# First layer's expert tiles: rows rounded up to 64 slots, two halves per tile, 40 tiles for 48

**Trace summary.** One profiled execution on the slowest core, in us unless ns is written; L12 is line 12 of the kernel. 1 busy time (PEld: TensorE's weight loads), 2 busy tenths in 40 slices (PEclk: granted clock), 3 DMA queues, 4 the chain that ended last, 5 costly groups with the idle time before them and its releaser, 6 DMA issues. The chain is left out here.

```text
span 1094.7 us, 20943 instructions
## 1 busy us (share of the span) xinstructions
PE 781.3 (71%) x6206; PEld 522.2 (48%) x6207; DVE 752.2 (69%) x2444; ACT 559.4 (51%) x1471; POOL 481.7 (44%) x591
## 2 busy tenths in 40 slices
PE   2698888888862866730578887756339999999950
PEld 1233333333251655520235454435228999999940
DVE  7988888887169212257747777735977888888868
ACT  2046666667522433334368888842126565566522
POOL 5634444430022777753203232212245666667634
PEclk9769999999785899985779999978559999999985
DMA  7857777651043333352000000004922222222339
GB/s 247 180 113 158 136 144 132 131 118 18 1 165 87 96 103 102 102 156 85 7 16 23 16 17 15 2 1 155 419 72 68 89 88 91 91 86 91 90 121 306
DMA packets 107032, 113.26 MB, mean 103 GB/s; under 512 B 10704, under 2 KB 97632, under 8 KB 106208
## 3 DMA queue, kind: packets, MB, share of 16 engines
q1 hardware_dynamic: 91056, 76.46, 26.0%
q0 software_dynamic: 12288, 33.57, 10.0%
q10 hardware_dynamic: 3616, 2.36, 0.9%
HBM read 76.12 MB, written 36.24 MB: 103 GB/s over the span
## 5 line engine op out<-in xcount | busy, mean ns | idle before, releaser
L495 ACT ACTIVATE a_E<-a_psB 128x512 f32<-128x512 f32 x256 | 145.6, 597 | 87.7 <-PE a_psB L685 76.0
L550 DVE TENSOR_REDUCE a_nm<-a_psA 128x2 f32<-128x512 f32 x256 | 165.7, 686 | 30.1 <-PE a_psA L655 29.1
L1884 PE MATMUL L_t_psG<-L_t_xT,L_t_wtile 128*128 128x128 f32 x1280 | 159.4, 278 | 1.7 <-ACT L_t_xT L1674 1.7
L1884 PEld LDWEIGHTS L_t_psG<-L_t_xT,L_t_wtile 128*128 128x128 f32 x1280 | 153.9, 193 | 12.6 <-issue 10.6
L1644 POOL DMA_INDIRECT L_results<-L_t_y,L_target x128 | 127.2, 994 | 72.3 <-DVE L_t_y L1813 51.5
L1638 POOL DMA_INDIRECT L_t_x<-L_normed,L_source x128 | 124.4, 972 | 58.0 <-PE L_t_psX L1872 27.8
L685 PE MATMUL a_psB<-a_qstk,a_kstk 60*128 60x256 bf16 x512 | 95.1, 284 | 19.1 <-ACT a_E L495 17.1
L655 PE MATMUL a_psA<-a_kstk,a_qstk 60*128 60x256 bf16 x512 | 99.7, 294 | 3.4 <-DMA a_kstk<-a_stack 2.3
L961 ACT ACTIVATE a_E<-a_S,a_nmax 128x128 f32<-128x128 f32 x256 | 98.7, 391 | 0.0
L1701 ACT ACTIVATE L_t_wtile<-L_wup 128x1024 f32 x80 | 83.5, 1045 | 22.0 <-issue 12.7
L701 PE MATMUL a_psND<-a_E,a_vpad 128*32 128x256 f32 x1024 | 85.9, 410 | 9.8 <-issue 9.2
(11 more groups left out here) (247 smaller groups left out, 1697.2 us busy)
## 6 DMA issues: line engine op xcount, KB each, us to landing
L_t_rows<-L_results SPq DMA_DIRECT2D x24, 512.0 KB, 4.8
a_stack<-a_hi SPq DMA_DIRECT2D x32, 192.0 KB, 2.6
a_qstk<-a_stack SPq DMA_DIRECT2D x32, 192.0 KB
a_kstk<-a_stack SPq DMA_DIRECT2D x32, 192.0 KB
a_stack<-a_mid SPq DMA_DIRECT2D x32, 128.0 KB, 2.6
L_normed<-L_r_xn SPq DMA_DIRECT2D x2, 2048.0 KB, 8.5
L_wdown<-in_L_down SPq DMA_DIRECT2D x1, 4096.0 KB, 35.0
L_wup<-in_L_up SPq DMA_DIRECT2D x1, 3072.0 KB, 17.2
```

What stands on the lines that cost most here:

```text
L495: nc.scalar.activation(E[:, c % 8], psB[c % 2][:], ACT.Exp, scale=SCALE0).then_inc(b_exp, 1)
L550: nc.vector.tensor_reduce(nm[:, v, tt, 4 * k + e:4 * k + e + 3:2], score_bank(b, c)[:], AX.X, ALU.max, negate=True).then_inc(a_max, 1)
L1884: last = nc.tensor.matmul(psG[b.u][:, f * P:f * P + P], wtile[:, b.u % 2, k, f * P:f * P + P], xT[:, b.u % 2, k, :], start=(k == 0), stop= ...
```

**Starting point.**

| | us |
|---|---|
| median of 3 runs | 1092.7 (1089.59 to 1093.67) |
| the profiled execution's own time | 1096.41 |
| its span in the trace | 1094.7 |
| first layer's tile loop, first gather begins | 354.24 |
| first layer's tile loop, last scatter ends | 480.14 |

**Computes.**

```python
scores = jnp.einsum('btd,de->bte', x, router_w)
probs = jax.nn.softmax(scores, axis=-1)
routing_weights, routing_idx = jax.lax.top_k(probs, 2)
routing_weights = routing_weights / jnp.sum(routing_weights, axis=-1, keepdims=True)
combine = jnp.einsum('btk,btke->bte', routing_weights, one_hot(routing_idx, 16))
g = jnp.einsum('btd,edf->ebtf', x, gate_w)      # 256 -> 96
u = jnp.einsum('btd,edf->ebtf', x, up_w)        # 256 -> 96
h = jax.nn.silu(g) * u
expert_out = jnp.einsum('ebtf,efd->ebtd', h, down_w)   # 96 -> 256
out = jnp.einsum('ebtd,bte->btd', expert_out, combine)
```

**Modification.** An expert's rows are rounded up to 64 slots (a run); a tile of 128 rows holds two runs, which may belong to two experts. The first layer has 79 runs at most, in 40 tiles; the second layer keeps runs of 128 and 80 tiles. TensorE multiplies each half of a tile by its own expert's weights, on 64 columns of the array. The weights of the second half are first copied to a buffer of their own, by ScalarE (up, 128x384) and VectorE (down, 96x256), so both engines now load expert numbers too.

```diff
-        most = (NB * TOK * top - NE) // TOK + NE
-        self.tiles = most + most % 2
+        self.parts, self.run = parts, P // parts
+        most = (NB * TOK * top - NE) // self.run + NE
+        self.tiles = -(-most // (U * parts)) * U
+        self.runs = self.tiles * parts
...
-            step(nc.vector.tensor_tensor(past[:], tile_no[:].unsqueeze(2).broadcast_to([1, NT, NE]),
-                                         src[0:1, :].unsqueeze(1).broadcast_to([1, NT, NE]), ALU.is_ge))
-            step(nc.vector.tensor_reduce(tile_sum[:], past[:], AX.X, ALU.add))
+            step(nc.vector.tensor_tensor(past[:], run_no[:].unsqueeze(2).broadcast_to([1, NRUN, NE]),
+                                         src[0:1, :].unsqueeze(1).broadcast_to([1, NRUN, NE]), ALU.is_ge))
+            step(nc.vector.tensor_reduce(run_sum[:], past[:], AX.X, ALU.add))
...
+        wup1 = m.sb("wup1", [P, 2, KT, 2 * F]) if PARTS > 1 else None
+        wdown1 = m.sb("wdown1", [HP, U, HT, D]) if PARTS > 1 else None
...
+            def copy_up1(b, e):
+                if not known_first(b, 2):
+                    act.wait_ge(up_done, b.after(1, -1))
+                nc.scalar.activation(wup1[:, b.u % 2], cfg.wup[:, bass.ds(e, 1)].rearrange("p o k f -> p (o k) f"), ACT.Copy)\
+                    .then_inc(up1_copied, 1)
...
-                def step(b):
+                def step(b, experts):
                     evacuate_y(b)
                     if not b.ahead(1).known_past(NT):
                         evacuate_h(b.ahead(1))
...
                     if not b.ahead(3).known_past(NT):
                         sigmoid(b.ahead(3))
+                    if not b.ahead(4).known_past(NT):
+                        copy_up1(b.ahead(4), experts[b.u + 4])
...
+            def copy_down1(b, e):
+                if not known_first(b, U):
+                    dve.wait_ge(down_done, b.after(1, FREE + 1 - U))
+                nc.vector.tensor_copy(wdown1[:, b.u], cfg.wdown[:, bass.ds(e, 1)].rearrange("p o k d -> p (o k) d"))\
+                    .then_inc(down1_copied, 1)
...
                         hidden(b.ahead(3))
+                        copy_down1(b.ahead(3), experts[b.u + 3])
...
+                if PARTS > 1:
+                    pe.wait_ge(up1_copied, b.after(1, 1))
...
-                    last = nc.tensor.matmul(psG[b.u], xT[:, b.u % 2, k, :], cfg.wup[:, bass.ds(e, 1), k, :],
-                                            start=(k == 0), stop=(k == KT - 1))
+                    for i in range(PARTS):
+                        r = slice(RUN * i, RUN * i + RUN)
+                        last = nc.tensor.matmul(psG[b.u][r], xT[:, b.u % 2, k, r], 
+                                                wup1[:, b.u % 2, k, :] if i else cfg.wup[:, bass.ds(e[i], 1), k, :],
+                                                start=(k == 0), stop=(k == KT - 1), skip_group_check=True)
...
-                    last = nc.tensor.matmul(psY[v][:], hidden, cfg.wdown[:, bass.ds(e, 1), k, :],
-                                            start=(k == 0), stop=(k == HT - 1))
+                    for i in range(PARTS):
+                        r = slice(RUN * i, RUN * i + RUN)
+                        last = nc.tensor.matmul(psY[v][r], hidden[:, r],
+                                                wdown1[:, b.u, k, :] if i else cfg.wdown[:, bass.ds(e[i], 1), k, :],
+                                                start=(k == 0), stop=(k == HT - 1), skip_group_check=True)
...
-        first = Experts("L0_", top=2, width=96, gate=2)
+        first = Experts("L0_", top=2, width=96, gate=2, parts=2)
```

More of the change, by code:

```diff
@@ L1286, with __init__, experts_of @@
 class Experts:
-    def __init__(self, name, top, width, gate, alpha=1.0, limit=None, biased=False):
+    def __init__(self, name, top, width, gate, alpha=1.0, limit=None, biased=False, parts=1):
         self.name, self.top, self.width, self.gate = name, top, width, gate
         self.alpha, self.limit, self.biased = alpha, limit, biased
-        most = (NB * TOK * top - NE) // TOK + NE
-        self.tiles = most + most % 2
+        self.parts, self.run = parts, P // parts
+        most = (NB * TOK * top - NE) // self.run + NE
+        self.tiles = -(-most // (U * parts)) * U
+        self.runs = self.tiles * parts
         self.hidden_tiles = -(-width // P)
         self.hidden_rows = width // self.hidden_tiles
-    def experts_of(self, nc, engine, t, n=U):
+    def experts_of(self, nc, engine, t, n=U, part=None):
+        runs = self.run_expert[0:1, bass.ds(t * U, n), :].rearrange("o t p -> o (t p)") if part is None else \
+            self.run_expert[0:1, bass.ds(t * U, n), part]
         return nc.values_load_multi_w_load_instructions(
-            self.tile_expert[0:1, bass.ds(t * U, n)], engines=[engine], min_val=0, max_val=NE - 1,
+            runs, engines=[engine], min_val=0, max_val=NE - 1,
             skip_runtime_bounds_check_because="route() makes them from counts and clamps them to NE - 1")[1]
@@ L1325, in experts @@
         cfg.weight = m.sb("weight", [P, NB, NE])
-        cfg.tile_expert = m.sb("tile_expert", [1, cfg.tiles], I32)
+        cfg.run_expert = m.sb("run_expert", [1, cfg.tiles, cfg.parts], I32)
         cfg.weights_loaded, cfg.loads = m.sem("weights_loaded"), 64 if cfg.biased else 32
@@ L1335, in route @@
 def route(nc, a, keep, cfg):
-    K, F, NT, KT = cfg.top, cfg.width, cfg.tiles, D // P
+    K, F, NT, KT, RUN, NRUN = cfg.top, cfg.width, cfg.tiles, D // P, cfg.run, cfg.runs
     TOKENS = NB * TOK
@@ L1352, in route @@
         total, rtotal = m.sb("total", [P, NB]), m.sb("rtotal", [P, NB])
-        tiles_of = m.sb("tiles_of", [P, NE])
+        runs_of = m.sb("runs_of", [P, NE])
         sums = m.sb("sums", [P, 2, NE])
@@ L1356, in route @@
         slot, top_slot, weight = cfg.slot, cfg.top_slot, cfg.weight
-        tile_no, past = m.sb("tile_no", [1, NT]), m.sb("past", [1, NT, NE])
-        tile_sum = m.sb("tile_sum", [1, NT])
+        run_no, past = m.sb("run_no", [1, NRUN]), m.sb("past", [1, NRUN, NE])
+        run_sum = m.sb("run_sum", [1, NRUN])
         psT = [m.psum(f"psT{i}", [P, KT, P]) for i in range(2)]
@@ L1399, in _ @@
             layernorm_gpsimd(nc, pool, veps, rstd, minus_half, s_const, s_veps, s_rstd)
-            for dst, pattern, base, step in ((row_no, [[1, P]], 1, 0), (tile_nos, [[1, NT]], 0, 0), (tile_no, [[1, NT]], 0, 0),
+            for dst, pattern, base, step in ((row_no, [[1, P]], 1, 0), (tile_nos, [[1, NT]], 0, 0), (run_no, [[1, NRUN]], 0, 0),
                                              (block_nos, [[P, NB], [NB * P, K]], 0, 0),
@@ L1514, in _ @@
             dve.wait_ge(counted, 1)
[L1515 to L1519, removed]
+            step(nc.vector.tensor_scalar(runs_of[:], psC[:], 1.0 / RUN, (RUN - 1.0) / RUN - 0.5 + 0.5 / RUN, ALU.mult, ALU.add))
+            step(nc.vector.tensor_scalar(runs_of[:], runs_of[:], ROUND, None, ALU.add))
+            step(nc.vector.tensor_scalar(runs_of[:], runs_of[:], ROUND, None, ALU.subtract))
+            src = runs_of[:]
             for i in range(4):
@@ L1524, in _ @@
                 src = dst
-            step(nc.vector.tensor_tensor(first_row[:], src, tiles_of[:], ALU.subtract))
-            step(nc.vector.tensor_scalar(first_row[:], first_row[:], float(P), 1.0, ALU.mult, ALU.add))
+            step(nc.vector.tensor_tensor(first_row[:], src, runs_of[:], ALU.subtract))
+            step(nc.vector.tensor_scalar(first_row[:], first_row[:], float(RUN), 1.0, ALU.mult, ALU.add))
             dve.wait_ge(ranked, 1)
@@ L1547, in _ @@
                 last.then_inc(marked, 1)
-            step(nc.vector.tensor_tensor(past[:], tile_no[:].unsqueeze(2).broadcast_to([1, NT, NE]),
-                                         src[0:1, :].unsqueeze(1).broadcast_to([1, NT, NE]), ALU.is_ge))
-            step(nc.vector.tensor_reduce(tile_sum[:], past[:], AX.X, ALU.add))
-            nc.vector.tensor_scalar(cfg.tile_expert[:], tile_sum[:], NE - 1.0, None, ALU.min)
+            step(nc.vector.tensor_tensor(past[:], run_no[:].unsqueeze(2).broadcast_to([1, NRUN, NE]),
+                                         src[0:1, :].unsqueeze(1).broadcast_to([1, NRUN, NE]), ALU.is_ge))
+            step(nc.vector.tensor_reduce(run_sum[:], past[:], AX.X, ALU.add))
+            nc.vector.tensor_scalar(cfg.run_expert[:].rearrange("o t p -> o (t p)"), run_sum[:], NE - 1.0, None, ALU.min)
             dve.wait_ge(marks_used, NB)
@@ L1576, in run_tiles @@
     F, K, NT, KT, HT, HP = cfg.width, cfg.top, cfg.tiles, D // P, cfg.hidden_tiles, cfg.hidden_rows
+    PARTS, RUN = cfg.parts, cfg.run
     with ExitStack() as ctx:
@@ L1601, in run_tiles @@
             "h_T hT_ready down_done y_ready y_free g_biased share_step w_copied")
+        up1_copied, down1_copied = m.sems("up1_copied down1_copied")
         joined = Combine(nc, m, keep, cfg, out)
@@ L1610, in run_tiles, with every_tile @@
         block = ctx.enter_context(nc.Block())
-        def every_tile(engine, body, experts=None):
```

(41 more changed lines are left out.)

**Forecast.** The prediction took GpSimd's gathers and scatters in the first layer's tile loop as the bound: 20.5 us saved less 2.2 us added gives 18.3 us, so 1074.4 us, range 1069 to 1085.

**Effect.** New time over old: 0.9923, so faster.

| | before | with the change |
|---|---|---|
| median | 1091.52 us (20 runs, 1087.82 to 1103.48) | 1086.68 us (20 runs, 1077.8 to 1106.25) |
| ratio | | 0.9923 (95%: 0.9895 to 0.9951) |
| ratio, timed again on another chip (10 runs) | | 0.9974 (0.9938 to 1.001) |
| profiled execution, own time and span | 1096.41 and 1094.7 us | 1092.65 and 1090.7 us |

The ratio leaves out executions in a slower state of the chip, which the medians include. The gain is between nothing and 1%, where 18.3 us (1.7%) were forecast. Spans of two single executions say little here: the first gather of the tile loop came between 350.97 and 364.69 us in the eight traces of this study, though the change alters hardly anything ahead of it. So what follows reads the tile loop, from the start of the first gather to the end of the last scatter.

What follows compares the result with a forecast made beforehand.

Steps and rivals of the forecast that it cites:

- That GpSimd paced the tile loop before: First layer's tile loop: GpSimd's gather and scatter set 2.57 us from one gather to the next; other engines wait.
- That eight tiles fewer take 20.5 us off: First layer's tile loop: 8 of 48 tiles go, so 16 indirect transfers of 1.28 us, 20.5 us off the path.
- That ScalarE's copy of the second halves' up weights fits into its idle time: First layer's tile loop: ScalarE's added copy, estimated at 0.57 us, fits its 1.55 us idle before each y.
- That halves of the columns run side by side: TensorE in the tile loop: twice as many matmuls, each on half the columns, should run in parallel.
- That TensorE's time per tile hardly grows: TensorE in the tile loop: its time per tile hardly grows, as the halves should run side by side.
- The rival by which the halves don't overlap and the kernel takes 1117 us: TensorE in the tile loop: halves add 0.63 us (up) and about 0.43 us (down), giving 3.63 us a tile; slower, chance 0.05.
- the 0.43 us for the down projection: TensorE, tile loop: extra time per tile for "down" weight loads and matmuls if halves don't overlap, about 0.43 us.
- The additions on the path: Routing table and start of the first layer's tile loop: together 2.2 us added to the path.
- the routing table: Routing table, 1x768 becoming 1x1280: two operations of 0.94 us grow by two thirds, adding 1.2 us.
- the start of the loop: Start of the first layer's tile loop: the first copies precede the first tiles, adding about 1 us.

**Why the prediction was wrong.**

The forecast was 1074.4 us (1069 to 1085); the change measured 1086.68.

- **That GpSimd paced the tile loop before** was right: 2.570 us a tile over the whole middle of the loop, with no wait over 0.3 us.
- **That eight tiles fewer take 20.5 us off** (16 transfers of 1.28 us) holds only while GpSimd stays the pacemaker. It didn't: the loop's middle took 2.872 us a tile in one trace and 2.819 in another, and the loop fell by 7.1 and 5.7 us.
- **That ScalarE's copy of the second halves' up weights fits into its idle time** is the step that failed. The size was right (0.57 us estimated, 0.52 measured), and ScalarE did have 1.55 us of idle time per tile. But that idle time lay ahead of y, where ScalarE waited for GpSimd. The copy was put behind the x eviction and the sigmoid, and TensorE's next up projection needs it; behind that projection come the transposes for which the next x eviction waits. This closes a ring of 2.46 us a tile, and as the engines also load expert numbers at each turn of the loop body (four tiles), four tiles take 10.6 us, more than GpSimd's 10.3. The copy's place is the main cause. With the copy moved ahead of the x eviction, and nothing else changed, the kernel took 1072.26 us (ratio 0.9814, 0.9769 to 0.9859), each of its four runs below the fastest of the change's thirty, and the loop 105.35 us instead of 118.81. With the copy made twice in its old place the loop took 138.37 us, a step at the full clock growing by 0.41 us though ScalarE kept 1.10 us of idle time in it.
- **The loading of expert numbers** was not in the forecast. At the full clock it is the other half of the cause: the ring alone, 4 x 2.46 = 9.8 us, would have stayed below GpSimd's 10.3. With the numbers laid out so that each engine loads eight neighbours, the pace was GpSimd's again (2.577 us) and the kernel took 1075.64 us (0.9865, 0.9791 to 0.994), the copy staying where the change puts it. So moving the copy brings back the whole gain in the loop, and these shorter loads bring back most of it.
- **TensorE's clock** was taken as constant. Both traces of the change had a stretch in the loop, of 20 and of 23 us, at a granted clock of 0.50 (1.2 GHz); there TensorE was busy nearly all the time (19.93 of 20 us), and its own work of 3.53 us a tile set the pace, not the ring. In the first of these traces the time below the full clock accounts, by difference, for 6.8 of the 13.5 us that the loop lost against the forecast; the long turns account for 2.6, the end of the loop for 3.5 and its start for 0.5. In the one trace each that was taken of them, the kernels with the copy moved ahead, with the shorter loads and without both copies stayed at 1.00 in the middle of the loop, so part of what they gain is the clock's; how large a part, no run separates.
- **That halves of the columns run side by side** was right: the halves of the up projection start 0.01 us apart. The Trainium skill, "TensorEngine Tiling (Array Packing)", section Key Properties, says that different tiles can load weights and multiply in parallel; the trace agrees, with starts 0.01 us apart. That TensorE's time per tile hardly grows was not right: from the start of the down projection to that of the transposes it took 1.63 us where it had taken 1.29, and at a clock of 0.50 a step of its work 3.53 us where it had taken 2.81. At the full clock this stayed hidden behind GpSimd: with both copies left out, and with expert 0's weights in the second halves, the loop took 104.96 us. The rival by which the halves don't overlap and the kernel takes 1117 us didn't come about; of its terms, the 0.43 us for the down projection stand in no row.
- **The additions on the path** were near enough: the routing table 1.1 us (1.2 forecast), the start of the loop 0.5 us (1 forecast). The end of the loop, 3.5 us longer because the ring paces the tiles whose gathers are over, was left out.

What makes the clock fall stays open. In both traces of the change it fell right behind a pause of TensorE at a turn (1.25 and 1.10 us idle). This is the first of them, with the transposes of one tile before it and after:

```profile
380.47 0.44 PE L1904 MATMUL L_t_psX<-ident,L_t_x 128*128 128x128 f32 x2
382.17 0.42 PE L1948 MATMUL L_t_psY<-L_wdown,L_t_hT 96*64 x1 [1.25 <-issue]
...
384.69 0.69 PE L1904 MATMUL L_t_psX<-ident,L_t_x 128*128 128x128 f32 x2
```

With TensorE loading only the first halves' numbers, every other one of the sixteen, its pauses at the turns were 2.1 us, and the clock was at 0.66 in the mean; with each engine loading eight neighbours it was at 1.00. But with the copy moved ahead, TensorE paused up to 1.1 us at turns too, and the clock stayed at 1.00; and before the change it fell for 3 us behind a wait of 1.02 us, where waits of that length are common. That first run comes nearest to changing TensorE's pauses alone; none lengthened them while GpSimd kept the pace.

**What to carry to other kernels.**

Idle time of an engine is only room for more work at the place in its order where it idles: before adding an operation, trace what it waits for and what waits for it, all the way round, and compare the length of that ring with the pace of the bottleneck. A change that leaves the pacing engine's time for a step as it was can still take the pace from it, by a ring that the change itself closes. Compare the other engines' own work for a step with that pace too, at the lower clock as well: TensorE's went from 2.81 us a tile to 3.53 there, with GpSimd at 2.57. And put copies that are needed later ahead of the waits, not behind them.

**What the runs showed of the hardware.**

A load of expert numbers into an engine's registers costs by how they lie, not only by how many they are: on TensorE, four neighbouring 4-byte numbers took 0.34 us, eight 0.59 us, sixteen 1.11 us, and eight with a gap of one number after each 2.12 us (1.85 on ScalarE, 1.83 on VectorE). The Trainium skill, "DMA: Bandwidth & Descriptors", section Latency and other measured facts, has a floor of about 600 ns for such a load. The loads of eight neighbours lie at it, but the load of four, in the last turn of the kernel whose numbers were laid out for shorter loads, took 0.34 us, so here it isn't a floor.

Matmuls on halves of 64 columns start 0.01 us apart, but a tile's work on TensorE grew all the same: with no wait between, from 1.29 to 1.63 us at the full clock from the start of the down projection to that of the transposes, and for a whole tile from 2.81 to 3.53 us at a granted clock of 0.50.
